# A five-engine kernel whose block ends without GpSimd's drain

### Which function is being tuned?

```python
def _L0_ffn_ref(x, router_W, router_b, W1, b1, W2, b2):
    logits = jnp.einsum('bsd,de->bse', x.astype(jnp.float32), router_W) + router_b
    probs = jax.nn.softmax(logits, axis=-1)
    top1 = jnp.argmax(probs, axis=-1)
    mask = jax.nn.one_hot(top1, N_EXPERTS, dtype=x.dtype)
    gates = mask * probs.astype(x.dtype)
    h = jax.nn.relu(jnp.einsum('bsd,edf->besf', x, W1) + b1[:, None, :])
    y = jnp.einsum('besf,efd->besd', h, W2) + b2[:, None, :]
    return jnp.einsum('bse,besd->bsd', gates, y)
...
x = x + 0.5 * _L0_ffn_ref(_layernorm(x), ...)
x = x + _L0_attn_ref(_layernorm(x), ...)     # linear attention, then a looked-up GELU of h @ w1, @ w2
x = x + 0.5 * _L0_ffn_ref(_layernorm(x), ...)
```

### What was edited?

The block is opened with one more argument, so that GpSimd's program ends without a drain. The other four engines keep theirs, the barrier stays, and so do all waits for landed outputs in SyncE's program.

```diff
-        block = ctx.enter_context(nc.Block())
+        block = ctx.enter_context(nc.Block(no_gpsimd_drain=True))
```

### What did one profiled run look like?

One profiled execution on the slowest core, in us unless ns is written; L12 is line 12 of the kernel. 1 busy time (PEld: TensorE's weight loads), 2 busy tenths in 40 slices (PEclk: granted clock), 3 DMA queues, 4 the chain that ended last, 5 costly groups with the idle time before them and its releaser, 6 DMA issues.

```text
span 231.9 us, 4549 instructions
## 1 busy us (share of the span) xinstructions
PE 194.2 (84%) x1415; PEld 161.5 (70%) x1415; DVE 128.2 (55%) x519; ACT 113.1 (49%) x321; POOL 123.6 (53%) x190
## 2 busy tenths in 40 slices
PE   5888579999999769689788979989856999999920
PEld 2754279999999548567553756786316999999920
DVE  5589512222236464848669787955502577777630
ACT  2720025555565487686869760511002766666610
POOL 7852577655875787393206343667720245555550
PEclk9999958999999997999999999999997999999985
DMA  6799497798751200799910000101153756867200
GB/s 179 239 374 342 137 374 231 248 317 283 279 158 57 81 21 21 304 422 415 409 52 0 3 1 12 37 28 49 43 192 109 298 185 235 259 213 239 94 0 0
DMA packets 29752, 40.26 MB, mean 174 GB/s; under 512 B 4229, under 2 KB 20392, under 8 KB 28704
## 3 DMA queue, kind: packets, MB, share of 16 engines
q1 hardware_dynamic: 23968, 33.58, 40.7%
q0 software_dynamic: 2496, 4.76, 7.4%
q10 hardware_dynamic: 3264, 1.62, 2.5%
HBM read 10.78 MB, written 14.46 MB: 109 GB/s over the span
## 4 chain that ended last, share of the span: by engine, by line
PE 52%; DVE 13%; POOL 10%; ACT 8%; DMA 6%; issue 5%; ACTq 1%; SPq 1%; POOLq 1%; DVEq 0%
PE bank L899 17%; PE bank L911 16%; PE bank L1035 4%; PE bank L1022 3%; POOL xnT L560 3%; POOL rstd L500 3%; PE bank L892 2%; DMA eqrq<-row_scratch 2%; PE bank L777 2%; DMA rb<-in_L_ffn_router_b_dram 2%; DVE ysb L1405 2%; DMA Xg<-xn_scratch,srcu 1%; ACT h L704 1%; PE bank L803 1%; DVE stat L1101 1%
## 5 line engine op out<-in xcount | busy, mean ns | idle before, releaser
L635 ACT ACTIVATE hT<-bank,ewc_own 128x128 f32<-128x128 f32 x184 | 52.4, 368 | 65.5 <-PE bank L899 64.0
L899 PE MATMUL bank<-xT,ewc_own 128*128 128x128 f32 x368 | 52.1, 288 | 1.3 <-DVE xT L1239 1.2
L911 PE MATMUL bank<-ew,hT 128*128 x368 | 49.8, 279 | 1.1 <-ACT hT L635 1.1
L899 PEld LDWEIGHTS bank<-xT,ewc_own 128*128 128x128 f32 x368 | 48.2, 204 | 1.7 <-issue 1.7
L911 PEld LDWEIGHTS bank<-ew,hT 128*128 128x128 f32 x368 | 45.7, 195 | 1.6 <-issue 1.6
L583 POOL DMA_INDIRECT out_dram<-ysb,eqrq x23 | 22.5, 979 | 32.7 <-DVE ysb L1266 30.2
L539 POOL DMA_INDIRECT Xg<-xn_scratch,srcu x23 | 22.0, 957 | 14.7 <-PE bank L892 6.5
L777 PE MATMUL bank<-ones_bf 128*128 128x512 bf16 x84 | 22.9, 400 | 4.7 <-POOL ident L445 2.6
L1245 DVE TENSOR_TENSOR ysb<-bank,ewc_own 128x128 f32<-128x128 f32 x23 | 6.7, 291 | 29.8 <-PE bank L911 25.4
L575 POOL DMA_INDIRECT row_scratch<-pay,posu x16 | 15.8, 987 | 13.5 <-DVE posu L1210 10.4
L560 POOL DMA_INDIRECT xnT<-slot_scratch,posu x16 | 15.6, 975 | 4.6 <-issue 4.3
(11 more groups left out here) (213 smaller groups left out, 321.2 us busy)
## 6 DMA issues: line engine op xcount, KB each, us to landing
ewc_own<-ew SPq DMA_DIRECT2D x46, 322.0 KB, 3.1
row_scratch<-xn SPq DMA_DIRECT2D x8, 1024.0 KB, 10.5
ew<-in_L_ffn_W_dram SPq DMA_DIRECT2D x1, 2048.0 KB, 11.9
ew<-in_L_ffn_W_dram SPq DMA_DIRECT2D x8, 256.0 KB, 7.6
slot_scratch<-ysb SPq DMA_DIRECT2D x23, 64.0 KB
eqrq<-row_scratch SPq DMA_DIRECT2D x15, 70.0 KB, 2.4
x<-in_L_attn_x_dram SPq DMA_DIRECT2D x4, 256.0 KB, 3.6
xn_scratch<-xn ACTq DMA_DIRECT2D x4, 256.0 KB, 6.7
```

The costliest lines, as they stand in the source:

```text
L635: last = A(hT[:, t.slot, c * P:(c + 1) * P], bank[2 + t.parity][:, c * P:(c + 1) * P], ACT.Relu, bias=ewc[t.ahead][:, B1_AT + c:B1_AT + c ...
L899: last = mm(bank[2 + t.parity][:, c * P:(c + 1) * P], ewc[t.ahead][:, c * P:(c + 1) * P], xT[:, t.slot, :], start=True, stop=True)
L911: last = mm(bank[4 + t.parity][:, 0:D], hT[:, t.slot, c * P:(c + 1) * P], ew[:, bass.ds(e[k], 1), W2_AT + c * D:W2_AT + (c + 1) * D].squee ...
```

### How fast was the old version?

| what | value |
|---|---|
| timed runs, median (lowest to highest of 3) | 244.31 us (244.06 to 252.72) |
| span of the profiled execution, first to last instruction | 231.9 us |
| device time of the profiled execution | not listed apart from its span |
| TensorE busy | 194.2 us (84% of the span) |
| GpSimd busy | 123.6 us (53%) |
| VectorE, ScalarE busy | 128.2 us (55%), 113.1 us (49%) |
| mean granted clock of TensorE | 0.953 of full speed |

### Faster or slower?

New time over old: 0.985, so faster.

The kernel takes 240.58 us with the change (median; 240.24 to 245.5 in 4 runs) and 244.19 us without it (4 runs). The ratio is 0.985, with an interval of 0.983 to 0.987: 3.6 us or 1.5% faster, clear of noise and under the line of 2%. Some executions of each kernel come out several us longer than the rest; the ratios here leave them out, while medians and ranges hold all of them.

A forecast was written before the change was run, and what follows sets the result against it. The prediction took the tail behind the last store, held by GpSimd's drain, as the bound. Removing its exposed part gives 244.3 less 5.1, 239.2 us (2.1% faster), with a range of 238.4 to 244.5 us.

The forecast's parts named there:

- Which engine the barrier waits for: At the block's end, SyncE's 5.2 us barrier wait is for GpSimd's drain, not for TensorE as the profile says.
- How much of the drain lies on the path: Of GpSimd's 7.65 us final drain, the part after 226.7 us, about 5.1 us, is not hidden behind the stores' landing.
- that the time falls by all that the tail loses: Nothing ahead of the block's end changes, so the time drops by 5.1 us, from 244.3 to 239.2 us, 2.1% faster.
- the time outside the span: The 12.4 us that a run has outside the traced span were assumed to stay with the change.
- The rival that the work must be done anyway: GpSimd's engine continues the drain's work outside the span and the program's end waits: 244.3 us, chance about one in three.
- The rival on the other side: The drain moves behind the barrier, starts at 226.8 us and runs 7.65 us: 246.9 us; chance of over 2% slower 0.02.

### Why was the prediction right, and where it was not?

**The main cause.** The gain comes from the tail: GpSimd's drain was the last thing that the barrier at the block's end waited for, 5.2 us after all outputs had landed. The tail from the start of the last store to the last instruction is 7.6 to 7.7 us in the four traces in which the drain ends GpSimd's program as before, and 2.7 us in both traces without it. With the drain alone put back into the changed kernel the time returned to that of before (ratio 0.997, interval 0.992 to 1.002, beside 0.983 for the changed kernel on the same chip).

**Which engine the barrier waits for: right.** The profile put SyncE's wait at the barrier down to TensorE. The prediction read it as GpSimd's, because TensorE's and VectorE's drains had ended at least 8 us earlier and GpSimd's ended at 231.8, a tenth before SyncE went on. Without that drain the wait is 0.2 us; with it put back by hand, 5.1 us.

**How much of the drain lies on the path: right in kind, a little large.** The prediction took the 7.65 us less what hides behind the landing of the stores, 5.1 us. The traces give 4.9 us. The changed block also has another form of barrier, with two semaphore instructions on every engine; it takes 0.3 us from SyncE's drain to the last instruction, where the old one took 0.1 us after GpSimd's.

**The step that failed: that the time falls by all that the tail loses, 5.1 us, to 239.2.** It fell by 3.6 us, to 240.58, inside the range but at 1.5% where 2.1% was forecast. Some 1.3 us of the 4.9 that the tail lost are not in the time. Measured once more, the changed kernel's ratio of 0.983 (0.977 to 0.989) is about 4.2 us, which agrees with 3.6 as well as with 4.9. Beside the changed kernel with the drain put back the gain is about 3.4 us, where the tails differ by 5.0. So a loss ahead of the tail is likely but not shown. Its place may be a halt between about 36 and 43 us, during the first mixture's gathers: TensorE stands idle there for 4.8 and 4.0 us in the two traces without the drain, for 2.1 to 3.7 us in five with it, and not at all in the first trace of the kernel before. Two traces against a spread of that size settle nothing, and why the halt would last longer was not tested; it stays open.

**What was read wrongly without harm: the time outside the span.** The prediction took 12.4 us (a time of 244.3 less a span of 231.9) for a constant part of every run. It is 1.7 to 1.9 us in every execution whose time and span are both known. The trace at hand was thus of an execution some 10 us shorter than the timed ones (231.9 and about 1.8 us, an estimate), and it alone of eight traces lacks the halt between 36 and 43 us, in which GpSimd, too, waits 2.0 to 2.9 us for something that the profile calls "remote" and cannot name. The sum survived because it was made of differences within the tail, which repeats to 0.1 us. The Trainium skill (Runtime: NRT & Kernel Launch, section "The ~15µs preamble/postamble breakdown") puts the time around a kernel at about 9 to 15 us, which seems to fit the 12.4. The device time of these runs does not hold so much beyond its span: 1.7 to 1.9 us is what was measured here.

**The rival that the work must be done anyway, one in three: fell.** The time outside the span is 1.7 to 1.9 us with and without the drain, so the work was not moved behind the last instruction; whether a small part of it returns ahead of the tail is the 1.3 us left open above. The drain is no waiting for stores either: with GpSimd made to wait until every store had landed, it still lasted 6.44 us, and that kernel was slower (ratio 1.007, interval 1.001 to 1.013). Its length goes by the number of indirect transfers since the last drain: with a second drain placed where GpSimd was idle ahead of the output's stores, the one at the end shrank from 6.5 us behind the last issue to 2.2, and the kernel was faster than before (ratio 0.981, interval 0.972 to 0.989) with its final drain still in place. The Trainium skill (DMA: Bandwidth & Descriptors, section "SWDGE vs HWDGE vs iDMA") says that transfers issued from GpSimd have their descriptors made in software on that engine; the trace agrees that they go a way of their own, with 2,496 packets in the queue marked software_dynamic, 32 for each of the 78; but no run shows what the drain does for each of them.

**The rival on the other side, that the drain is only put behind the barrier and the time becomes 246.9 us: fell.** The trace of the changed kernel has no such drain, and its last instruction comes 0.3 us behind SyncE's drain.

### What carries over to other kernels?

Where GpSimd issues many indirect transfers, look at the drain rows at the block's end before the busy shares: the drain is not counted as busy, and here it held the last 5 us of the program. Here SyncE's own waits for the landed outputs stayed, and the drain could be left out; what leaving it out means for a program that runs afterwards was not tested. The other way is a second drain where GpSimd is idle, so that the last one has little left to do. Compare the ends of two traces from a common event such as the last store, because the spans of the two traces of the kernel before differ by 9.7 us for reasons that lie far ahead of the end.

### What was not expected of the hardware?

- GpSimd's drain costs 0.08 to 0.09 us for each indirect transfer issued since the last drain (2.2 us for 23, 4.6 us for 55, 6.44 us for 78, all of 128 rows); the 6.44 us were taken with all of them landed. The other engines' drains at the block's end took 7 ns (SyncE) to 1.26 us (ScalarE).
- The kernel before, unchanged, reached its last store at 224.29 us in one traced execution and at 233.90 us in another, with gathers of equal length (944 against 942 ns) that started later. In the second, TensorE stood idle for 3.7 us at one place where it was busy in the first.
